# Expert phase: a 64-row product for the token weights, and the residual added tile by tile

### What is the reference?

```python
x = x + ao                                   # residual of the attention
h = rmsnorm(x, ln2_w)
t = h.reshape(-1, d)                         # 2048 tokens
probs = jax.nn.softmax(t @ gate_w.T, axis=-1)
topv, topi = jax.lax.top_k(probs, K)         # 6 of 16 experts
topv = topv / jnp.sum(topv, axis=-1, keepdims=True)
cw = jnp.zeros((T, E)).at[jnp.arange(T)[:, None], topi].add(topv)
g = jnp.einsum('td,eid->eti', t, eg_w)
u = jnp.einsum('td,eid->eti', t, eu_w)
hh = jax.nn.silu(g) * u
routed = jnp.einsum('eti,edi,te->td', hh, ed_w, cw)
shared = jax.nn.silu(t @ sg_w.T) * (t @ su_w.T) @ sd_w.T
out = x + (routed + shared).reshape(b, s, d)
```

### Which lines change?

The weights' tensors get 64 rows in place of 49; the 15 more are zero in `cw`, and the 0/1 matrix has zeros there too. The add of Y to X is taken out of the head of GpSimd's program and done by tiles of 128 x 256, one behind GpSimd's work of each of the first 16 steps; VectorE waits for the tiles that it is about to add to, in the first pass, and no longer for the whole at its start.

```diff
-CW_ROWS = CW_LOW + EXPERTS + 1
+CW_ROWS = 2 * CW_LOW
...
                 if not (isinstance(it, int) and it == 0):
                     ve.wait_ge(added, 2 * (it * GROUPS + g) + n)
+                else:
+                    ve.wait_ge(x_plus, g * GROUP + 2 * n + 2)
                 ve.tensor_tensor(x, o_ps[n][:], x, ALU.add).then_inc(added, 1)
...
+        def pool_residual(pool, t):
+
+            pool.tensor_tensor(e.X[:, t], e.X[:, t], e.Y[:, t], ALU.add).then_inc(x_plus, 1)
+
         def pool_pass(pool, it, first=False, last=False):
             for i in range(STEPS):
                 pool_low(pool, it, i)
+                if first and i < BATCHES:
+                    pool_residual(pool, i)
...
-                pool.tensor_tensor(e.X[:].rearrange("p t d -> p (t d)"), e.X[:].rearrange("p t d -> p (t d)"),
-                                   e.Y[:].rearrange("p t d -> p (t d)"), ALU.add).then_inc(x_plus, 1)
                 pool_pass(pool, 0, first=True)
...
                 gate_vector(ve)
-                ve.wait_ge(x_plus, 1)
                 ve_pass(ve, 0, first=True)
```

### Where does the old version spend its time?

How to read it: one execution, slowest core, us unless ns; L and a number is a source line. 1 busy time by engine, 2 the same in 40 slices (tenths; PEclk the granted TensorE clock), 3 DMA queues, 4 the chain that set the end, 5 groups by cost and what they waited for, 6 DMA issues and landing times. The chain is left out here.

```text
span 1711.0 us, 25954 instructions
## 1 busy us (share of the span) xinstructions
PE 1548.3 (90%) x9584; PEld 1335.4 (78%) x9584; DVE 880.2 (51%) x1682; ACT 647.5 (38%) x1885; POOL 647.7 (38%) x519
## 2 busy tenths in 40 slices
PE   2469999999999948999999999997899999969887
PEld 2359999989999947777777777775699999857776
DVE  6653334334337665333333333346566667668776
ACT  0335444444444423222222222224355555534443
POOL 4113431231234540254362727223244444324554
PEclk8779999999999975999999999997899999989999
DMA  5020100000000010001010100005000000000000
GB/s 202 1 103 1 74 25 26 1 26 26 1 1 1 2 54 1 1 11 44 1 54 0 54 0 0 0 2 175 1 1 1 1 0 1 2 1 10 12 9 19
DMA packets 13899, 40.43 MB, mean 24 GB/s; under 512 B 1648, under 2 KB 8112, under 8 KB 12144
## 3 DMA queue, kind: packets, MB, share of 16 engines
q1 hardware_dynamic: 12960, 36.43, 6.2%
q10 hardware_dynamic: 848, 2.76, 0.5%
HBM read 37.09 MB, written 2.10 MB: 23 GB/s over the span
## 5 line engine op out<-in xcount | busy, mean ns | idle before, releaser
L1048 POOL TENSOR_TENSOR in_lo<-inner,in_hi 128x512 fp32r<-128x512 f32 x100 | 128.4, 1284 | 300.1 <-ACT in_hi L1007 300.1
L1031 DVE TENSOR_TENSOR gated<-m_bank,silu 128x512 f32<-128x512 f32 x100 | 69.1, 691 | 281.3 <-PE m_bank L809 280.1
L1002 ACT ACTIVATE silu<-m_bank 128x512 f32<-128x512 f32 x100 | 59.7, 598 | 355.3 <-PE m_bank L809 355.3
L601 POOL TENSOR_TENSOR b_prob<-b_prob,b_rec 128x512 f32<-128x512 f32 x64 | 66.7, 1042 | 309.7 <-DVE b_rec L570 309.7
L807 PE MATMUL m_bank<-m_hT_hi,m_hi 128*128 128x512 f32 x400 | 158.4, 396 | 0.0
L808 PE MATMUL m_bank<-m_hT_lo,m_hi 128*128 128x512 f32 x400 | 157.9, 395 | 0.0
L809 PE MATMUL m_bank<-m_hT_hi,m_lo 128*128 128x512 f32 x400 | 157.2, 393 | 0.0
L515 ACT ACTIVATE b_prob<-b_prob,b_nmax 128x128 f32<-128x128 f32 x256 | 99.2, 389 | 85.8 <-DVE b_nmax L564 85.8
L1582 ACT ACTIVATE t_prob<-t_bank,t_nmax 128x128 f32<-128x128 f32 x256 | 90.5, 369 | 90.9 <-DVE t_nmax L1656 90.9
L807 PE MATMUL m_bank<-m_hi,in_hi 128*128 128x256 f32 x400 | 122.1, 305 | 0.2 <-POOL in_lo L1048 0.2
L809 PE MATMUL m_bank<-m_hi,in_lo 128*128 128x256 f32 x400 | 111.7, 279 | 0.0
(11 more groups left out here) (316 smaller groups left out, 4522.7 us busy)
## 6 DMA issues: line engine op xcount, KB each, us to landing
m_raw<-in_w_moe SPq DMA_DIRECT2D x20, 448.0 KB, 3.5
w_raw<-in_w_attn SPq DMA_DIRECT2D x6, 1024.0 KB, 5.1
fw_raw<-in_w_ffn SPq DMA_DIRECT2D x1, 3072.0 KB, 10.4
fw_raw<-in_w_moe SPq DMA_DIRECT2D x5, 448.0 KB, 9.4
X<-in_x SPq DMA_DIRECT2D x4, 512.0 KB, 13.6
fw_raw<-in_ctxT ACTq DMA_DIRECT2D x1, 2048.0 KB, 12.5
a_ctxn<-in_ctx SPq DMA_DIRECT2D x1, 2048.0 KB, 18.5
w_raw<-in_w_attn SPq DMA_DIRECT2D x1, 2048.0 KB, 16.3
```

Of the source, the lines that this page charges most:

```text
L601: pool.tensor_tensor(prob[:, h], prob[:, h], over_groups(rec[:, j % 2, h]), ALU.mult).then_inc(norm_done, 1)
L1002: act.activation(silu[:, i % 2], g_ps[i % 2][:], ACT.Silu).then_inc(silu_done, 1)
L1031: ve.tensor_tensor(gated[:, par], u_ps[par][:], silu[:, par], ALU.mult).then_inc(gated_done, 1)
L1048: pool.tensor_tensor(in_lo[:, i % RING], inner[:, i % 2], in_hi[:, i % RING].bitcast(F32), ALU.subtract).then_inc(in_lod, 1)
```

### How fast was the old version?

| what | before |
|---|---|
| profiled execution, its own time | 1712.79 us |
| its span | 1711.0 us |
| PE busy, of the span | 1548.3 us (90%) |
| DVE busy | 880.2 us (51%) |
| ACT busy | 647.5 us (38%) |
| POOL busy | 647.7 us (38%) |
| PE busy from 626 to 642 us (head of the expert phase) | 0.85 of 16 us |
| PE busy from 800 to 900 us (inside the passes) | 100.00 of 100 us |
| POOL busy from 800 to 900 us | 46.63 of 100 us |
| DVE busy from 800 to 900 us | 35.99 of 100 us |

### What was expected?

The kernel was taken as TensorE-bound through most of its span, but bound by a serial VectorE chain where the expert phase begins. The sum was 1715.45 - 8.5 + 0 = 1707.0 us, range 1702 to 1711.

### Faster or slower?

About level: a run takes 0.43% less time than it did.

The kernel after the change takes 1707.15 us (median of 19 runs, 1702.09 to 1709.59), the kernel before in the same series 1714.37 us (19 runs). The ratio is 0.9957, with a 95% interval of 0.9948 to 0.9966: faster by 0.43%. The profiled execution's span is 1703.9 us, where it was 1711.0 us.

The account below looks back on a forecast made before the run.

Parts of the forecast that it names:

- one term of -8.5 us: Head of the expert phase: without the big add, VectorE's last scale step takes 0.17 us, not 8.69; everything behind comes 8.5 us earlier.
- the two engines exclude each other: First scale's last step: nothing in the program makes VectorE wait for GpSimd's 8.80 us add, so they seem to exclude each other over SBUF.
- the tile adds are free in the passes: First pass: sixteen adds of about 0.55 us on a GpSimd less than half busy; VectorE's sums, one operand from PSUM, don't stall.
- the wider product costs the same: Spreading product: 64 rows keep the 49-row cost, including the weight load's wait of 0.35 us.
- the feared 0.589 us per product: Strongest rival: 64-row products cost 0.589 us against 0.500, so 8.9 us eat the gain: 1715.8 us; no separate chance given.
- an overlapped load: Third way: 64 rows let the weight load overlap, up to 100 x 0.35 us more gain, near 1672 us; chance 6 in 100.
- the "+ 0" for the passes: Passes of the expert phase: tile adds and wider product together add 0 us to the sum.

### Why the time was predicted right, and what the sum lacked

The forecast was 1707.0 us, from one term of -8.5 us; 1707.15 us were measured, 0.9957 of the time before (0.9948 to 0.9966). The range of 1702 to 1711 us held it. The main cause is the one forecast: VectorE's last step of the first scale no longer waits for GpSimd's big add, which makes the way to the first scaling 8.46 us shorter. Two terms of opposite sign that the sum did not have partly cancel. That the forecast came within 0.2 us is luck: it began from a time before of 1715.45 us, where the 19 runs beside the kernel after gave 1714.37 us, and the measured gain is 7.2 us, not 8.5.

- **Main cause: the big add blocked the last VectorE step of the normalisation's first scale.** Before the change GpSimd's add of Y into X took 8.80 us, and a VectorE step of 0.17 us that began 0.13 us behind it took 8.69 us; ScalarE and TensorE waited for that scale. After the change the step takes 0.17 us, and the way from VectorE's last adds to Y to the first scaling shrank from 13.36 to 4.90 us, 8.46 us less. With the tile adds alone, at 49 rows, the kernel took 0.9948 of the time before (0.9931 to 0.9966), about 8.9 us less; with the 64 rows alone the step took 8.70 us again and the kernel 1.0029 (1.0013 to 1.0046).
- **That the two engines exclude each other was argued in the forecast and is now shown.** With the sixteen tile adds back to back at the old place, the small VectorE steps took 0.65 us instead of 0.17, one add each, and the kernel took 1.0025 of the time before (1.0012 to 1.0038); about 3.2 us of that, 0.2%, are the longer steps of the passes told of below. The Trainium skill, "SBUF — State Buffer", section "Who interferes with whom", says that a VectorE instruction with two SBUF inputs contends with a GpSimd instruction that reads SBUF, over a pair of ports that it calls an exclusive lock. The trace agrees, 8.69 us behind one add and 0.65 us behind a short one.
- **That the tile adds are free in the passes held; their size did not.** They were estimated at 0.55 us, a sixteenth of the big add, and take 0.736 us; other adds of 128 x 256 in the trace before took 0.738 us. VectorE's sums there kept 0.691 us, and once the clock has risen the steps that carry a tile add are as long as those behind them, 4.79 us.
- **That the wider product costs the same held.** Its weight load waits 0.35 us at 49 rows and at 64, and with 64 rows and all tensors of the steps at their old places a step took 4.760 us, as before the change. So neither the feared 0.589 us per product nor an overlapped load came about. The Trainium skill, "TensorEngine Tiling (Array Packing)", section "Key Properties", says that a change of tiling mode drains TensorE. The 0.35 us at both sizes agree with one mode for both; no run here shows the drain by itself.
- **The step that failed: the "+ 0" for the passes.** The forecast took the passes to keep their pace. Each step grew from 4.760 to 4.793 us, 3.2 us over the 95 steps from the fifth spreading product to the last. The rows were my first explanation, and it fell: a 49-row product in the enlarged tensors still took 4.793 us, and 64 rows with the old places 4.760 us. The 15 more columns for each of 16 batches in the weights' tensor push the tensors behind it on by 960 bytes in each partition, and that makes the step longer. With 49 rows, the tile adds and only in_hi and in_lo moved by 960 bytes, a step took 4.827 us. By what mechanism TensorE's products draw apart stays open.
- **A second term, of the other sign.** In the profiled pair 2.0 us (1.11 + 0.86) came from the stretch in which TensorE's clock rises, at a granted 0.68 where it was 0.50 in the 5 us from the first spreading product on. The shorter head does not bring it: with the tile adds alone, where the head is just as short, the way from the first scaling to the first spreading product took 38.08 us (631.19 to 669.27), as long as the 38.11 us before, while with the 64 rows alone, where the head is long, it took 35.49 us (639.46 to 674.95). Whether the larger or moved tensors have a part in it stays open. There is one profile of each kernel, and this way took 35.2 to 37.0 us in all three others that start the passes with a short head: a 49-row product in the enlarged tensors, 64 rows with the old places, and 49 rows with in_hi and in_lo moved. The times point both ways: 8.46 us less and 3.2 us more leave 5.3 us less for the change, where the interval of its ratio gives 5.8 to 8.9 us less; the 64 rows alone, with 3.2 us more in the steps, took 2.2 to 7.9 us more, which leaves no room for 2 us less.

The account of the profiled pair is then -8.46 + 3.2 - 2.0 + 0.2 = -7.1 us, with 0.2 us from the stages before and behind, and the span shrank by 1711.0 - 1703.9 = 7.1 us.

### What carries over to other kernels?

A small VectorE step that took as long as the GpSimd instruction beside it, 8.69 us in place of 0.17, was blocked here, not slow: move a long elementwise GpSimd instruction away from a serial chain of small VectorE steps on SBUF operands, to where VectorE takes one of its operands from PSUM (its sums kept 0.691 us there). Cut into sixteen pieces at the same place, the add only spread the wait: twelve steps took 0.65 to 0.71 us. One of the twelve reads a single tensor, so a count of operands alone does not tell which steps are safe. When a change alters the size of a tensor, compare the spacing of TensorE's instructions in loops that it doesn't touch, since the tensors behind it have moved; a spacer, or the altered tensor put last, shows at once whether that costs anything.

### What was not expected of the hardware?

Moving tensors in SBUF changes the pace of a loop in which TensorE is busy throughout. A 49-row product with the tile adds ran at 4.760 us per step, at 4.793 us where the weights' tensor was enlarged by 960 bytes in each partition, and at 4.827 us with 960 bytes between inner and in_hi; the kernels took 0.9948, 0.9962 and 0.9983 of the time before. With the 960 bytes between inner and in_hi, about half of the 67 ns come in the gate and up products, which read no moved tensor (about 2.83 us per step without the spacer, 2.86 us with it). The granted clock was 1.00 between 740 and 1120 us in all three. That no VectorE, ScalarE or GpSimd work was added to those steps speaks for an effect of the places themselves, but which accesses meet was not tried.
